# A state-space scan as one update per three time steps, on (sequence, state) partitions, with products and readout on TensorE

## The edit

It is a rewrite of the whole kernel body. Both halves go together: rows are ordered by time, then sequence, 32 rows for each time step. A layer is 12 updates, each of three time steps, in units of four updates (12 time steps, 384 rows). A unit goes through projection, convolutions and dt in eight slots (`pre_slots`); then products of dt and of dt x over the three steps are formed, and 16 slots of them are stored to DRAM (`xd`). Per update they are loaded again, stacked on partitions (`tstack`, `kt`). One update is done in two halves `gp` of eight sequences by two channel sets: a partition is a (sequence, state number) pair, the free axis 1024. TensorE multiplies the stacked rows by constants (powers of -n) to give the three-step factor less one, and by B to give the input; VectorE updates the state by two instructions. The outputs y of three steps are read out by TensorE products with C against the state, multiplied by the loaded rows on VectorE and summed on TensorE. The convolutions are done by ScalarE products and GpSimd adds. The ends of the layers go by 13 tiles of 96 rows. All engines follow one list `ORDER`, unrolled over the layers.

The diff, cut to its core (lines of the old file only where they stand for the scan and the sum):

```diff
-            def scan(U, n, j):
-                c0, c1 = SLICES[j]
-                s = N * U + n
-                buf = (NS * n + j) % 2
-                dve.wait_ge(a_ready, NS * s + j + 1)
-                if j in (0, half_at):
-                    dve.wait_ge(u_ready, 2 * s + (2 if j else 1))
-                if j == 0:
-                    if n >= 2 or not isinstance(U, int) or U > 0:
-                        dve.wait_ge(t_done, NT * (s - 1))
-                nc.vector.tensor_tensor_scan(state[:, n % 2, SEQ * c0:SEQ * c1], decay[:, buf, 0:SEQ * (c1 - c0)],
-                                             drive[:, n % 2, SEQ * c0:SEQ * c1], 0.0, ALU.mult,
...
-                nc.vector.scalar_tensor_tensor(out=yacc[h][0:r, i, :], in0=hT[0:r, (NT * n + i) % TBANKS, :],
-                                               scalar=C_sb[h][0:r, i, n:n + 1], in1=yacc[h][0:r, i, :],
-                                               op0=ALU.mult, op1=ALU.add).then_inc(y_done, 1)
...
+def pre_slots(l, i):
+    inx = [("inx", l, i, m) for m in range(KD)]
+    ing = [("ing", l, i, m) for m in range(KD)]
+
+    def conv(v, c):
+        return [("conv", l, i, v, c)] + ([("csilu", l, i, v, c - 1)] if c else [])
+
+    wnext = [("w_in", l + 1)] if i == UNITS - 1 and l + 1 < LAYERS else []
+    xnext = [("w_x", l + 1)] if i == UNITS - 1 and l + 1 < LAYERS else []
+    rnext = [("rows", l + 1)] if i == UNITS - 1 and l + 1 < LAYERS else []
+    return [
+        [("hist", l, i)] + inx,
+        conv(0, 0) + ing[0:2] + conv(0, 1),
+        conv(0, 2) + ing[2:4] + wnext + conv(0, 3),
+        [("csilu", l, i, 0, 3)] + conv(1, 0) + conv(1, 1),
+        conv(1, 2) + conv(1, 3),
+        [("csilu", l, i, 1, 3), ("projn", l, i), ("crep", l, i)] + xnext + [("brep", l, i), ("zed", l, i),
+                                                                          ("cb", l, i), ("softp", l, i)],
+        [("dt", l, i)] + [("xnat", l, i, s) for s in range(3)] + [("prod", l, i)] + rnext,
+        [("store", l, i)],
+    ]
+
...
+def scan_half(l, c, gp):
+    return ([("read", l, c, gp)] if c else []) + ([("step", l, c, gp)] if c < CH else [])
+
+
+def post_stage(l, c, k):
+    if k == 0:
+        return ([("ysum", l, c)] if c else []) + [("ystat", l, c), ("yrstd", l, c)]
+    if k == 1:
+        return [("ynorm", l, c), ("yturn", l, c)]
+    if k == 2:
+        return [("gate", l, c), ("outp", l, c)] + ([("w_post", l + 2)] if c == CH and l + 2 < LAYERS else [])
+    if l + 1 == LAYERS:
+        return []
+    return [("xrstd", l + 1, c), ("xnorm", l + 1, c), ("xturn", l + 1, c)]
...
+    second = pre_slots(0, 1)
+    out += second[0] + [("load", 0, 0)] + second[1] + [("load", 0, 1)]
...
+        xd = nc.dram_tensor("xd", (CH + 2, SLOTS, SEQS, DI), F32, kind="Internal").ap()
...
+            def load(l, c):
+                n, u, j = CH * l + c, unit(l, c // UC), c % UC
+                r = n % 2
+                sp.wait_ge(stored_x[j], 16 * (u + 1))
+                if n >= 2:
+                    sp.wait_ge(input_full, n_input(0, n - 2, 1))
+                elif n == 0:
+                    taken(sp, ("hid", TILES - 1))
+                    sp.wait_ge(e_norm, 3 * TILES)
+                for h in range(2):
+                    a = 64 * h
+                    sp.dma_start(tstack[a:a + 8 * NA, r, 0].rearrange("p g d -> p (g d)"),
+                                 xd[1 + c, A_SLOTS[0]:A_SLOTS[1]].rearrange("s (b a g) d -> (s b) a (g d)", a=2, g=2)[:, h, :]
+                                 ).then_inc(t_in[r], 16)
+                    sp.dma_start(tstack[a:a + 8 * NU, r, 1].rearrange("p g d -> p (g d)"),
+                                 xd[1 + c, U_SLOTS[0]:U_SLOTS[1]].rearrange("s (b a g) d -> (s b) a (g d)", a=2, g=2)[:, 1 - h, :]
+                                 ).then_inc(t_in[r], 16)
+                if c:
+                    if c >= 3:
+                        sp.wait_ge(read_done, n_read(l, c - 2, 1))
+                    elif l:
+                        sp.wait_ge(read_done, n_read(l - 1, CH - c % 2, 1))
+                    if l == 0 and c < 3:
+                        sp.wait_ge(ones_done, 1)
+                    for h in range(2):
+                        a = 64 * h
+                        sp.dma_start(kt[a:a + 8 * NK, c % 2].rearrange("p g d -> p (g d)"),
+                                     xd[1 + c, K_SLOTS[0]:K_SLOTS[1]].rearrange("s (b a g) d -> (s b) a (g d)", a=2, g=2)[:, h, :]
+                                     ).then_inc(k_in[c % 2], 16)
+                load_y(l, c)
+                if c == CH - 1:
+                    load_y(l, CH)
+
...
+                elif kind == "store":
+                    _, l, i = item
+                    sp.wait_ge(i_step, 4 * (unit(l, i) + 1))
+                    for j in range(UC):
+                        sp.dma_start(xd[1 + UC * i + j].rearrange("s q d -> q s d"),
+                                     xs[SEQS * j:SEQS * j + SEQS, :, :]).then_inc(stored_x[j], 16)
...
+                elif kind == "conv":
+                    _, l, i, v, c = item
+                    n = n_conv(l, i, v, c)
+                    acc = conv_out(v, c)
+                    for k in range(TAPS - 1):
+                        m = (TAPS - 1) * n + k
+                        pool.wait_ge(multiplied, TAPS * n + k + 2)
+                        if k:
+                            pool.wait_ge(added, m)
...
+                    for k in range(TAPS - 1):
+                        m = (TAPS - 1) * n + k
+                        if m >= CRING:
+                            act.wait_ge(added, m - CRING + 1)
+                        nc.scalar.activation(prods[:, m % CRING, :], pads[:, v, c, SEQS * k:SEQS * k + UT], ACT.Copy,
+                                             scale=par_sb[:, l % 2, w + k:w + k + 1]).then_inc(multiplied, 1)
...
+                elif kind == "read":
+                    _, l, c, gp = item
+                    n = n_read(l, c, gp)
+                    pe.wait_ge(stepped, n_input(l, c - 1, gp))
+                    if n > 1:
+                        pe.wait_ge(read_done, n - 1)
+                    elif gp == 0:
+                        pe.wait_ge(zeroed, 4)
+                    if gp == 0:
+                        pe.wait_ge(lq_zeroed, 1)
+                        moved(pe, ("crep", l, min(c, CH - 1) // UC))
+                    for h in range(2):
+                        a = 64 * h
+                        mm = nc.tensor.matmul(readout[a:a + MQ, :], lq[:, c, 2 * h + gp, :], state[:, gp, h, :],
+                                              start=True, stop=True)
+                    mm.then_inc(read_full, 1)
+                elif kind == "step":
+                    _, l, c, gp = item
+                    r = (CH * l + c) % 2
+                    pe.wait_ge(t_in[r], 64 * ((CH * l + c) // 2 + 1))
+                    if c:
+                        n = n_decay(l, c, gp)
+                        if n > 1:
+                            pe.wait_ge(decayed, n - 1)
+                        for h in range(2):
+                            a = 64 * h
+                            mm = nc.tensor.matmul(decay[:, h, :], c_decay[a:a + 8 * NA, :], tstack[a:a + 8 * NA, r, 0, gp, :],
+                                                  start=True, stop=True)
+                        mm.then_inc(decay_full, 1)
+                    n = n_input(l, c, gp)
+                    if n > 1:
+                        pe.wait_ge(stepped, n - 1)
+                    moved(pe, ("brep", l, c // UC))
+                    for h in range(2):
+                        a = 64 * (1 - h)
+                        mm = nc.tensor.matmul(inject[:, h, :], lu[a:a + 8 * NU, unit(l, c // UC) % 2, 2 * (c % UC) + gp, :],
+                                              tstack[a:a + 8 * NU, r, 1, gp, :], start=True, stop=True)
+                    mm.then_inc(input_full, 1)
+                elif kind == "ysum":
+                    _, l, c = item
+                    b = claim(pe, item)
+                    for gp in range(2):
+                        pe.wait_ge(read_done, n_read(l, c, gp))
+                        mm = nc.tensor.matmul(dense_ps[0:ROWS, b, :], c_sum[:, gp, :], prod_y[:, gp, :],
+                                              start=(gp == 0), stop=(gp == 1))
+                    mm.then_inc(full[b], 1)
...
+                elif kind == "prod":
+                    _, l, i = item
+                    u = unit(l, i)
+                    dve.wait_ge(v_done, 3 * u + 3)
+                    moved(dve, ("xnat", l, i, 2))
+                    nc.vector.tensor_tensor(xs[:, S12, :], xs[:, D1, :], dt2[:], ALU.add).then_inc(p_made, 1)
+                    nc.vector.tensor_tensor(xs[:, P12:V1D2 + 1:V1D2 - P12, :], xs[:, D1:V1 + 1:V1 - D1, :],
+                                            dt2[:].unsqueeze(1).to_broadcast([P, 2, DI]), ALU.mult).then_inc(p_made, 1)
+                    dve.wait_ge(cb_step, 5 * u + 5)
```

(110 more changed lines are left out.)

1788 lines of the change are left out of this document (895 added, 893 removed).

## What the kernel has to compute

```python
DI, N, K, L = 512, 16, 4, 4
A = -jnp.arange(1, N + 1, dtype=dtype)
for l in range(L):
    res_x = x
    xn = _layernorm(x, ln_g[l], ln_b[l])
    xr = jnp.einsum('bsh,ph->bsp', xn, in_proj_w[l])
    x_inner, res = jnp.split(xr, 2, axis=-1)
    x_inner = jax.nn.silu(x_inner)
    for c in range(2):
        x_inner = jax.nn.silu(_causal_dwconv(x_inner, conv_w[l, c], conv_b[l, c]))
    proj = jnp.einsum('bsd,pd->bsp', x_inner, x_proj_w[l])
    dt_raw, Bm, Cm = (proj[..., :1], proj[..., 1:1 + N], proj[..., 1 + N:])
    dt = jax.nn.softplus(dt_raw * dt_proj_w[l][:, 0] + dt_proj_b[l])
    def step(h, inp_t):
        dt_t, x_t, B_t, C_t = inp_t
        h = h + dt_t[..., None] * (h * A + x_t[..., None] * B_t[:, None, :])
        y = jnp.einsum('bdn,bn->bd', h, C_t)
        return (h, y)
    _, ys = jax.lax.scan(step, h0, xs)      # h0 = 0, shape (32, 512, 16)
    y = ys.transpose(1, 0, 2) + x_inner * D[l]
    y = _layernorm(y, mamba_ln_g[l], mamba_ln_b[l]) * jax.nn.sigmoid(res)
    x = res_x + jnp.einsum('bsd,hd->bsh', y, out_proj_w[l])
```

## Where the time went without the edit

| | before |
|---|---|
| median of 3 runs | 1682.13 us |
| span of the profiled execution | 1680.7 us |
| VectorE (DVE) busy | 1467.8 us, 87% |
| TensorE (PE) busy | 1097.3 us, 65% |
| GpSimd (POOL) busy | 900.0 us, 54% |
| ScalarE (ACT) busy | 698.6 us, 42% |
| DMA moved | 57.98 MB, mean 34 GB/s |

### One profiled run, no edit

One profiled execution on the slowest core, in us unless ns is written; L12 is line 12 of the kernel. 1 busy time (PEld: TensorE's weight loads), 2 busy tenths in 40 slices (PEclk: granted clock), 3 DMA queues, 4 the chain that ended last, 5 costly groups with the idle time before them and its releaser, 6 DMA issues.

```text
span 1680.7 us, 19185 instructions
## 1 busy us (share of the span) xinstructions
PE 1097.3 (65%) x5452; PEld 858.5 (51%) x5452; DVE 1467.8 (87%) x1815; ACT 698.6 (42%) x1301; POOL 900.0 (54%) x444
## 2 busy tenths in 40 slices
PE   5495796457944695568845796558845795474344
PEld 4373674345733584356734584347634574363333
DVE  3505999999899988999899988999899988999975
ACT  0125556334553355335543455325633455342221
POOL 1204685657745574558645665557545674575410
PEclk9796798767976797778975897778976897576557
DMA  5001011100010001101100001101100102010000
GB/s 185 14 0 58 29 36 37 61 22 29 30 36 22 27 24 38 68 22 29 44 20 24 22 22 58 49 22 35 37 22 22 29 16 63 22 43 22 0 28 14
DMA packets 28644, 57.98 MB, mean 34 GB/s; under 512 B 4465, under 2 KB 9073, under 8 KB 27769
## 3 DMA queue, kind: packets, MB, share of 16 engines
q1 hardware_dynamic: 28536, 56.70, 10.9%
HBM read 54.01 MB, written 2.67 MB: 34 GB/s over the span
## 4 chain that ended last, share of the span: by engine, by line
DVE 39%; PE 31%; issue 18%; ACT 6%; DMA 4%; DVEq 1%; POOL 1%; ACTq 0%; POOLq 0%; SPq 0%
DVE state L1078 14%; PE dense_ps L779 13%; DVE yacc L1091 10%; PE hT L872 7%; DVE yacc L963 4%; PE dense_ps L759 4%; PE dense_ps L788 2%; PE dense_ps L896 2%; DVE dt L1016 2%; DMA dtraw<-bt_dram 1%; PE dense_ps L739 1%; DMA bt_dram<-bt 1%; DVE ynT L976 1%; DVE yacc L950 1%; DVE x_tok L950 1%
## 5 line engine op out<-in xcount | busy, mean ns | idle before, releaser
L478 POOL TENSOR_TENSOR drive<-xi,b_row 128x1152 f32<-128x1152 f32 x256 | 674.5, 2636 | 427.2 <-DVE state L1078 303.3
L1078 DVE TENSOR_TENSOR_SCAN state<-decay,drive 128x468 f32<-128x468 f32 (+1 forms) x640 | 702.1, 1103 | 47.1 <-ACT decay L649 43.5
L872 PE MATMUL hT<-ident,state 128*120 128x128 f32 (+1 forms) x2560 | 456.0, 326 | 418.9 <-DVE yacc L1091 287.8
L872 PEld LDWEIGHTS hT<-ident,state 128*120 128x120 f32 (+1 forms) x2560 | 352.9, 160 | 528.8 <-DVE yacc L1091 330.8
L649 ACT ACTIVATE decay<-dt 128x455 f32<-128x455 f32 (+1 forms) x640 | 344.6, 543 | 579.6 <-DVE state L1078 576.4
L1091 DVE SCALAR_TENSOR_TENSOR yacc<-hT,C,yacc 120x512 f32<-120x512 f32 x512 | 370.5, 724 | 7.9 <-PE hT L872 7.6
L779 PE MATMUL dense_ps<-xpad,diag 128*128 128x288 f32 x1024 | 265.2, 404 | 0.0
L493 POOL TENSOR_TENSOR yacc<-yacc,scaled_state 96x512 f32<-96x512 f32 x128 | 169.0, 1320 | 137.8 <-ACT scaled_state L660 137.8
L779 PEld LDWEIGHTS dense_ps<-xpad,diag 128*128 128x128 f32 x1024 | 185.0, 188 | 45.1
L453 POOL TENSOR_TENSOR rstd<-var_eps,minus_half 128x5 f32<-128x5 f32 x22 | 26.0, 1180 | 209.7 <-DVE var_eps L946 209.7
L739 PE MATMUL dense_ps<-wout_sb,ynT 128*120 128x256 f32 (+1 forms) x320 | 89.1, 435 | 41.7 <-DVE ynT L976 39.4
(11 more groups left out here) (89 smaller groups left out, 972.1 us busy)
## 6 DMA issues: line engine op xcount, KB each, us to landing
b_row<-bt_dram SPq DMA_DIRECT2D x128, 288.0 KB, 3.3
win_sb<-w_in SPq DMA_DIRECT2D x4, 1024.0 KB, 4.8
state<-patches SPq DMA_DIRECT2D x2, 1728.0 KB, 7.7
dtraw<-bt_dram SPq DMA_DIRECT2D x8, 288.0 KB, 3.4
wout_sb<-w_out SPq DMA_DIRECT2D x4, 512.0 KB, 4.3
hid_dram<-xn SPq DMA_DIRECT2D x8, 120.0 KB, 1.8
yacc<-hid_dram SPq DMA_DIRECT2D x8, 120.0 KB, 2.3
out<-x_tok SPq DMA_DIRECT2D x8, 120.0 KB, 1.9
```

The lines of the kernel that those rows point to most:

```text
L478: nc.gpsimd.tensor_tensor(drive[:, n % 2, :].rearrange("p (c t) -> p c t", c=KD)[:, PAIRS[j], :], xi[h][:, PAIRS[j], :], b_row[:, n % BRIN ...
L872: mm = nc.tensor.transpose(hT[0:r, k % TBANKS, P * c:P * c + P], state[:, n % 2, TOK * c + t:TOK * c + t + r], ident[:])
L1078: nc.vector.tensor_tensor_scan(state[:, n % 2, SEQ * c0:SEQ * c1], decay[:, buf, 0:SEQ * (c1 - c0)], drive[:, n % 2, SEQ * c0:SEQ * c1], 0 ...
```

## Measured

The edit cost 8.3% of the run time.

The kernel after the change took 1824.03 us (median of 4 runs, 1816.05 to 1829.97) against 1682.18 us for the kernel before; the ratio is 1.083, with a 95% interval of 1.080 to 1.0865. It is 142 us slower, where 412 us less had been forecast, and it lies outside the range.

A forecast was written before the change was run, and what follows sets the result against it. The prediction took TensorE as the bound, VectorE close behind: 96 half-steps at 11 us (1056 us), plus 165 us before the scan and 50 us after, gave 1271 us; predicted 1270 us, range 1110 to 1460.

The forecast's parts named there:

- VectorE's work: Scan half-step: two state updates and a readout product 3.4 us, tiles 2.1, units 2.8; about 8.4 us, close behind TensorE.
- The update of 1024 elements: VectorE's state update in the scan: about 1.36 us each, at 1.23 ns an element, two per half-step.
- TensorE's work: Scan half-step: products 5.7 us, projections and turns about 4.5; 10.2 us in all, making TensorE the bound.
- The price of a product: TensorE's 512-column float32 scan product: 0.72 us from 404 ns for 288 columns, taken as 0.8.
- the products of a half-step: TensorE in the scan: six 512-column products (decay, input, readout) and a y sum, 5.7 us.
- the term for waits: Scan half-step: chains over four engines (statistics, power, norm, turn) expose some waits, so 11 us taken against TensorE's 10.2.
- The convolution: On GpSimd: 24 adds at about 1.0 us, 24 us per unit of eight half-steps, ScalarE's products beside it; neither bounds.
- The way to the other side: Slower case: PE-VectorE ping-pong, convolution chain and store-to-load hop in line, 16 us or more a half-step, about 1750 us; chance 0.08.
- The exchange between TensorE and VectorE: Scan half-step: the PE-to-VectorE ping-pong, named as standing in line in the slower case; no size of its own.
- The trip through memory: State inputs stored and loaded, about 110 MB, requested two updates ahead: should hide; in the slower case the hop stands in line.
- The lead-in: Before the scan: embedding, constants and a first unit, an estimated 165 us.
- the tail: After the scan: about 50 us of head.

## Looking back

### Why the prediction was wrong

**The main cause.** The kernel takes 1824 us, 142 us more than before, because TensorE, GpSimd and ScalarE all run one list in which each step at the end of a layer stands directly behind the one that feeds it on another engine. TensorE therefore idled 595 us in three places (286.0 us for the norm of x, 214.2 for the gate, 94.5 for the norm of y), with the scan's next readout, which needed none of them, behind it in its list; VectorE idled 428 us for that readout. Moving these items to half-steps of their own, with no work changed, took the kernel from 1824 to 1506 us, which is 10.5% under the kernel before. The three waits fell to 76 us; not all of that came back, since new waits took the place of some (TensorE's idle time in all fell by 271 us).

**VectorE's work was sized well.** The forecast was 8.4 us a half-step; it is 7.2 (688.3 of 1501 us). The update of 1024 elements, forecast at 1.36 us, takes 1.22, and the readout's product 0.69. The scan and the sums did leave VectorE, whose busy time fell by 665 us. This was right, and was worth nothing on its own, because VectorE was no longer the bound.

**TensorE's work was sized well, in part by luck, but was not the bound.** The forecast said 10.2 us a half-step and that TensorE would bound; it is busy 9.3 us of 15.6. The test of it: with the scan's products cut to a quarter of their columns, TensorE's busy time fell by 162 us and the time by 20. In the reordered kernel the same cut took 114 us off TensorE and 31 off the time. The price of a product was right partly by luck. It was read from 404 ns for 288 columns, but that is the mean of one record of the profile, and a product leaves two, which overlap: the 1024 records were 512 products, busy 265.2 us, so 0.52 us each, which would have made 0.92 us for 512 columns. The scan's products took 0.54 to 0.68 us each, less than the forecast 0.8, and the sum of y 1.15 (110.7 us for 96), so that the products of a half-step came to 4.8 us where 5.7 had been put. The last section shows the two kinds side by side.

**The step that failed was the term for waits.** "I take 11 us per half-step" allowed 0.8 us over TensorE's 10.2 for chains over four engines. The half-step takes 15.6 us, of which TensorE works 9.3: 6.3 us of waiting. The prediction had named the chain (statistics, power, norm, turn) but gave it no length from the order in the diff. It could have been added up: in one half-step, TensorE's turn of x stands behind three GpSimd instructions of 0.2 to 0.6 us, these behind up to six convolution adds at 1.0 us in GpSimd's list, then a norm of 0.6 us on ScalarE; the turn of y follows by the same road. In the longest case of the trace this was 11.7 us of idle TensorE in one half-step, with two turns of y behind it because two layers meet there; elsewhere one turn of y follows, and the wait for the norm of x is 5.6 us on average.

**The convolution was off the bound but not off the path.** The forecast set its 24 us per unit of eight half-steps against the unit's length and took it as hidden. GpSimd was indeed busy only 26% of the span. Yet with the adds and tap products cut to a quarter of their rows the time fell by 98 us, and with the norms in the layers taken from constants, so that ScalarE did not wait for GpSimd's numbers there, by 161 us. An engine at a quarter of its time can hold up the others by what stands in front in its list.

**The way to the other side was named, too cheaply.** It put two-engine waits and the convolution's chain in line, at 16 us a half-step and 1750 us in all, and had a chance of 0.08. The measured half-step is 15.6 us, so its number was near, but mostly for another reason: the ends of the layers, which it does not name, held TensorE up. Of what it names, the convolution counts (98 us, above). The exchange between TensorE and VectorE cost VectorE 26.0 us in all ahead of the update, for the decay. The trip through memory was not part of it in this kernel: TensorE waited for loaded rows once, 33.8 us, before the first update, though the page after has 130.78 MB moved instead of 57.98. In the reordered, faster kernel it does show: VectorE waited 52.9 us for loaded rows, in seven waits.

**The ends were short by about 100 us.** The lead-in took 230 us where 165 had been put, with that first wait for memory in it; the tail took 88 us where 50 had been put. The reordered kernel has 227.5 and 78 us there. With the scan's 1501 us for the forecast 1056 they make up the whole miss: 445 + 65 + 38 = 548 us of 1819 - 1271. Of the scan's 445, the reordering gave back 303 us (1501 to 1198). The rest, 142 us (the same figure as the loss, by chance), was not taken apart by any run, and the reordered kernel, at 1506 us, is still above the forecast range. It shows 112 us of TensorE waiting for the readout's products on VectorE ahead of the sum of y, and 77.7 us of TensorE idle in 12 stretches ahead of the projection. The profile names no releaser for the latter; by the code, TensorE waits there for the last silu of the convolution. No run moved either.

**What was not separated.** The x part of the reordering alone gave 152 us, and part of its wait went to the turn of y (94.5 to 202.6 us). The part for y and the gate was not run alone, so their own share is known only as the difference, 166 us, given the x part.

**The clock followed the waits.** TensorE's granted clock was 0.744 of full over the kernel after (0.786 before). A pair of readout products (one row of four records) took 1.07 us behind 3.4 us of other products, and 1.95 us at 629.91, behind the idle time and the short turns. The first place, the idle stretch and the second by windows of the kernel after (stretch and length in us, then busy us of TensorE, its weight loads, VectorE, ScalarE and GpSimd; the granted clock is the figure ahead of the last two), and then the first place in its timeline:

```profile
601.00:603.00 2.00, 2.00 (x9) 0.47 (x8) 0.69 (x1) 1.89 (x4) 1.55 (x3) 1.00 0.00 0
612.00:624.00 12.00, 0.27 (x4) 0.26 (x2) 3.51 (x5) 2.35 (x4) 9.44 (x18) 0.58 0.00 0
629.90:634.00 4.10, 4.10 (x11) 1.43 (x12) 0.77 (x2) 3.98 (x10) 1.26 (x2) 0.50 0.00 0
```

```profile
601.00 1.07 PE L863 MATMUL readout<-late,lq 128*48 128x512 f32 x4
```

The clock is 1.00 (2.4 GHz) at the first and 0.50 (1.2 GHz) at the second. With less work in the same order (the products cut) the mean clock fell to 0.670; with the same work and fewer waits (the reordering) it rose to 0.783. The Trainium skill, "TensorE: Matmul & The Clock Gate", section "HAM oscillation — how this bites in real kernels", says that waits between short bursts of products put the array back to its slow clock, so that each burst starts slow. The traces agree. The output product's record took 551 ns with 214.2 us of waiting ahead of it in all, 634 ns with 266.8 (the products cut), and 415 ns in the reordered kernel, where that wait is gone. The section's example waits for DMA, while here the waits were for ScalarE and VectorE.

That the engines are independent until a semaphore joins them is the first point of "What this means for kernel authors" in the Trainium skill's "Trainium Architecture — The Big Picture". The trace agrees, and shows the other side: one wait at the head of TensorE's list held up the readout behind it and, through it, VectorE for 16.26 us.

### What to carry to other kernels

When a change takes work off the bound engine and leaves every engine under two thirds busy, sum the path, not the work: walk the list of the engine that feeds the recurrence, and for each item that reads another engine's result add what stands ahead of that result in the other engine's list. Items that nothing in the recurrence needs belong a stage behind their inputs; here that alone was worth 318 of 1824 us. To see whether an engine's work matters, cut it and leave the waits, and read what the engine's busy time really lost: 162 us less on TensorE gave back 20.

### What the runs showed of the hardware

Waiting costs TensorE twice: the same pair of readout products took 1.07 us at a granted clock of 1.00 and 1.95 us at 0.50. Nor does a product shrink with its columns: cut from 512 to 128, the mean record of the decay product went from 741 to 372 ns, half and not a quarter, at a mean clock that also fell (0.744 to 0.670); how much of that is the clock and how much a fixed cost was not separated.

A pair of products can cost little more than half of two. The first row below is the two products of a sum of y, which go into the same outputs; the second is a pair of readouts, whose outputs start 64 partitions apart. Both rows are two products (four records) of 512 columns with 128 partitions of input, at a granted clock of 1.00:

```profile
607.25 1.88 PE L893 MATMUL dense_ps<-late,cst_sb 128*96 128x512 f32 x4
...
609.06 1.06 PE L863 MATMUL readout<-late,lq 128*48 128x512 f32 x4
```

They took 1.88 and 1.06 us. That the place of the outputs is what lets the pair overlap is read from the code; no run varied it.

And ScalarE's tap products and GpSimd's adds of 384 columns took 0.61 and 1.0 us each; where six adds followed one another, in 6.51 us, ScalarE's products went at the pace of the adds.
